# Moving three groups of loads in the queue of a one-core decoder layer

### What does this kernel compute?

```python
x = x + min_gru(rmsnorm(x, w_rms_mix), Wg, bg, Wv, bv, Wd, bd)
x = x + sliding_attn(rmsnorm(x, w_rms_attn), Wqkv, Wo)      # 16 heads, causal
x = x + glu_ffn(rmsnorm(x, w_rms_ffn), Wgate, Wup, Wout)    # silu(gate) * up, then Wout
# around it:
x = layernorm(x0 + x)
x = layernorm(x + cross_attention(x, ctx, mask, Wq, Wk, Wv, bv))
x = layernorm(x + experts(x, Wr, Wi, Wo))                   # 8 experts, the best 2 of each row
```

### What was edited?

Three groups of loads change place in the sync engine's queue, and gate, up and Wi change order among themselves. The second contexts (tiles 4 to 7) go right behind the third load of x. The experts' output weights go behind tile 0's scratch write. Wout goes behind tile 0's stack fetch.

```diff
@@ -301,11 +301,14 @@
             load(raw[:, R_XWV, :], xWv, "w_in_o")
             load(raw[:, R_WO, :], Wo, "w_in_o")
             load_x(2)
+            load_ctx(1)
             load_column(2, w_ffn, "w_col_f")
+            load(raw[:, R_WI:R_WI + EXPERTS, :], Wi.rearrange("e d h -> d e h"), "w_in_e")
+            load(raw[:, R_UP:R_UP + FF, :], Wup.rearrange("(n p) k -> p n k", p=P), "w_in_u")
             load(raw[:, R_GATE:R_GATE + FF, :], Wgate.rearrange("(n p) k -> p n k", p=P), "w_in_g")
-            load(raw[:, R_UP:R_UP + FF, :], Wup.rearrange("(n p) k -> p n k", p=P), "w_in_u")
-            load(raw[:, R_WI:R_WI + EXPERTS, :], Wi.rearrange("e d h -> d e h"), "w_in_e")
-            load(wmo_sb[:], Wmo.rearrange("e h d -> h e d"), "w_in_m")
+
+            def load_experts_out():
+                load(wmo_sb[:], Wmo.rearrange("e h d -> h e d"), "w_in_m")
 
             def load_out():
                 load(raw[:, R_OUT:R_OUT + FF, :], Wout.rearrange("p (n k) -> p n k", k=P), "w_in_out")
@@ -354,10 +357,10 @@
                 sp.wait_ge(S["moe_out"], k + 1)
                 sp.dma_start(out[k], x_all[:, k, 0:P]).then_inc(S["stored"], 16)
 
-            load_ctx(1)
             parts_save(0)
+            load_experts_out()
+            parts_stack(0)
             load_out()
-            parts_stack(0)
             parts_save(1)
             load_ctx(2)
             parts_stack(1)
```

### What did one profiled run look like?

The page is one execution under the profiler, slowest core; times in us unless marked ns, Lnnn a source line. Parts: engine busy times, 40 slices in busy tenths (PEclk is TensorE's granted clock), DMA queues, the critical chain, the costliest instruction groups (busy, mean ns, idle before and its releaser), DMA issues.

```text
span 224.2 us, 6948 instructions
## 1 busy us (share of the span) xinstructions
PE 207.9 (93%) x2170; PEld 173.5 (77%) x2170; DVE 184.0 (82%) x667; ACT 172.2 (77%) x663; POOL 140.7 (63%) x302
## 2 busy tenths in 40 slices
PE   7889999999999999999999999999998999998840
PEld 3569988998988799799778988798795898874310
DVE  3673775479879799987998999989997897999984
ACT  4799987986898796889699889986677867646730
POOL 5454545637568765777468766974648847548452
PEclk9999999999999999999999999999999999999997
DMA  4998645575732424002300464434560000000001
GB/s 101 258 263 196 175 112 127 142 163 115 178 110 52 105 55 108 0 7 49 108 1 16 107 165 107 121 99 107 139 151 7 6 24 15 16 0 1 12 24 35
DMA packets 33715, 20.05 MB, mean 89 GB/s; under 512 B 20496, under 2 KB 31248, under 8 KB 33680
## 3 DMA queue, kind: packets, MB, share of 16 engines
q1 hardware_dynamic: 32992, 19.35, 34.6%
q10 hardware_dynamic: 688, 0.26, 0.4%
HBM read 14.16 MB, written 5.24 MB: 87 GB/s over the span
## 4 chain that ended last, share of the span: by engine, by line
PE 57%; DVE 16%; ACT 9%; issue 7%; DMA 5%; SPq 4%; POOL 2%; POOLq 0%; DVEq 0%; ACTq 0%
PE ps L966 8%; PE ps L931 5%; PE ps L843 5%; PE ps L1048 5%; PE ps L898 4%; PE ps L920 4%; PE ps L989 4%; DMA k_stack<-qk_scratch 3%; PE ps L877 3%; PE ps L857 3%; PE ps L900 2%; DVE acc L2488 2%; PE ps L780 2%; PE ps L1029 2%; SPq L343 2%
## 5 line engine op out<-in xcount | busy, mean ns | idle before, releaser
L2373 DVE TENSOR_REDUCE neg_max<-ps 128x4 f32<-128x512 f32 x64 | 43.1, 677 | 4.9 <-PE ps L900 4.6
L1707 ACT ACTIVATE probs<-ps 128x512 f32<-128x512 f32 x64 | 38.5, 607 | 4.2 <-PE ps L920 3.9
L464 POOL TENSOR_TENSOR lrs<-mv,neghalf 128x1 f32<-128x1 f32 x48 | 26.6, 555 | 23.9 <-DVE mv L2418 8.4
L464 POOL TENSOR_TENSOR rs<-ss,neghalf 128x1 f32<-128x1 f32 x48 | 27.2, 569 | 21.3 <-ACT junk L1626 21.0
L966 PE MATMUL ps<-xT,guT 128*128 128x128 f32 x256 | 34.0, 276 | 0.0
L1048 PE MATMUL ps<-w_moe,y2T 128*128 128x512 f32 x64 | 32.6, 599 | 0.4 <-ACT terms L1786 0.4
L966 PEld LDWEIGHTS ps<-xT,guT 128*128 128x128 f32 x256 | 31.2, 192 | 0.3
L524 POOL TENSOR_SCALAR_AFFINE_SELECT probs<-probs 128x600 f32<-128x600 f32 x32 | 24.3, 760 | 7.5 <-ACT probs L1707 7.2
L898 PE MATMUL ps<-k_stack,q_stack 125*128 125x128 bf16 x256 | 24.9, 219 | 1.2 <-DMA k_stack<-qk_scratch 1.0
L920 PE MATMUL ps<-q_stack,k_stack 128*128 128x128 bf16 x256 | 24.8, 219 | 0.0
L920 PEld LDWEIGHTS ps<-q_stack,k_stack 128*128 128x128 bf16 x256 | 18.9, 99 | 3.8 <-issue 2.3
(11 more groups left out here) (156 smaller groups left out, 585.5 us busy)
## 6 DMA issues: line engine op xcount, KB each, us to landing
q_stack<-qk_scratch SPq DMA_DIRECT2D x48, 96.0 KB
k_stack<-qk_scratch SPq DMA_DIRECT2D x48, 96.0 KB
qk_scratch<-qk_parts SPq DMA_DIRECT2D x16, 192.0 KB, 2.7
ctx_sb<-in_ctx_dram SPq DMA_DIRECT2D x4, 256.0 KB, 3.7
qk_scratch<-qk_parts SPq DMA_DIRECT2D x16, 64.0 KB, 2.6
out_dram<-x_all SPq DMA_DIRECT2D x16, 64.0 KB, 1.6
x_all<-in_x_dram SPq DMA_DIRECT2D x2, 256.0 KB, 3.1
raw<-in_L_ffn_Wi_dram SPq DMA_DIRECT2D x1, 512.0 KB, 5.4
```

The lines of the kernel that those rows point to most:

```text
L464: nc.gpsimd.tensor_tensor(dst, src, neghalf[:], ALU.pow).then_inc(S[rsd], 1)
L1707: nc.scalar.activation(probs[:, b, n, :, :], view("probs", 4 * k + n), ACT.Exp, scale=HD ** -0.5).then_inc(S["att_p"], 1)
L2373: nc.vector.tensor_reduce(neg_max[:, b, QUARTER * n:QUARTER * n + QUARTER], view("scores", 4 * k + n), AX_X, ALU.max, negate=True).then_in ...
```

### What were the times without the change?

| what | value |
| --- | --- |
| time, median of 3 runs | 226.24 us (226.13 to 228.22) |
| the profiled execution, its time and its span | 226.2 us, 224.2 us |
| TensorE busy | 207.9 us (93%) |
| VectorE busy | 184.0 us (82%) |
| ScalarE busy | 172.2 us (77%) |
| GpSimd busy | 140.7 us (63%) |
| chain that ended last: TensorE, VectorE, ScalarE, DMA | 57%, 16%, 9%, 5% |
| queue of the sync engine: bytes, share of 16 DMA engines | 19.35 MB, 34.6% |

### Did it help?

Run time stayed within half a per cent, up by 0.36%.

The changed kernel takes 227.14 us (median of 22 runs, 226.23 to 229.15), the kernel before 226.38 us (22 runs, 225.67 to 228.22). The ratio is 1.0036, 95% interval 1.0021 to 1.0051: 0.8 us slower.

The account below looks back on a forecast made before the run. TensorE was taken as what the kernel lives on, though DMA engines are full until about 18 us. Shifts absorbed, the sum was 0 to 0.5 us gained of 226.24, 0.3 taken: 225.9 us, 8 in 10 between 224.0 and 227.6.

Parts of the forecast that it names:

- since the first scores run 3.8 us after the last fetch was issued, a delay of the fetch by 1 us should be absorbed: Tile 0's first scores at 24.30 us, last stack fetch issued at 20.16 us: either shift of the fetch should be absorbed.
- The size of that shift, 1 us for 256 KB more in front: Ahead of tile 0's fetch: 512 KB of experts' weights replace Wout's 256 KB, 1 us more at about 250 GB/s.
- The gain from early contexts: Turn of tile 4's context at 17.23 us: contexts loaded behind x come several us early, TensorE gains perhaps 0.1 us.
- Taking the 512 KB out of the way of the write: Tile 0's second scratch write, issued at 15.83 us, may land up to 0.5 us earlier without the experts' weights ahead.
- The way to the slow side that the prediction named: Wout delays tile 1's write and fetch 1 us or more; waits of 1 to 2 us in two tiles: 229 us.

Follow-up runs that it names:

- with 768 KB: Changed kernel with Wout put back between tile 0's write and its fetch, so 768 KB stand in front of the fetch; 227.91 us, 1.0076 of the kernel before.
- the kernel with early contexts and nothing in front: Changed kernel with the experts' output weights put back ahead of tile 0's scratch write, Wout still behind the fetch; 225.66 us, 0.9984 of the kernel before.
- The four kernels with early contexts and no wait: Experts' weights ahead of the write (0.9984); only early contexts and new order of Wi, up, gate (0.9981); weights in halves (0.9982); contexts alone moved (0.9970).

### Why was the prediction wrong?

Forecast were 225.9 us, 0.3 us gained; measured are 227.14 us, 0.8 us lost. The time lies inside the stated range of 224.0 to 227.6 us, but only because the range was wide: it went the other way, by a delay that the forecast held to be absorbed. The main cause: 512 KB of experts' output weights, put between tile 0's scratch write and its stack fetch, make the fetch land later than TensorE needs it. TensorE then stood still for 0.78 and 1.01 us before the first scores in two profiles of the changed kernel, and the first scores came 0.95 and 1.18 us later, counted from the turn of tile 0's first GRU result on TensorE (the GRU turn, ahead of every read of a moved load), than in kernels where TensorE waits neither for this fetch nor for the contexts. With these weights put back ahead of the write, and nothing else, the kernel took 225.66 us instead of 227.14 (the kernel before 226.25 us beside it, 226.38 us beside the changed one).

- **The step that failed: since the first scores run 3.8 us after the last fetch was issued, a delay of the fetch by 1 us should be absorbed.** The gap of 3.8 us was taken for slack, but the fetch itself fills it. The profile before had the rows that say so: in its chain of waits the last fetches of two later tiles take 3.79 and 4.00 us from issue to landing.

```profile
150.93 3.79 DMA k_stack<-qk_scratch
...
166.14 4.00 DMA k_stack<-qk_scratch
```

  Tile 0's last fetch was issued at 20.16 us; 3.79 to 4.00 us later is 23.95 to 24.16 us, and the scores ran at 24.30 us. The slack was 0.15 to 0.35 us at most (an estimate from these rows), and perhaps nothing: in both profiles of the changed kernel another 0.24 us passed between the landing and the scores. The prediction put the delay at 1 us, and this subtraction would have left most of it to be paid. In the changed kernel the last fetch took 4.68 and 4.92 us to land.
- **The size of that shift, 1 us for 256 KB more in front, was about right.** With none or 256 KB in front of the fetch the first scores did not wait for it; with 512 KB they came 0.95 and 1.18 us late (mean 1.06), with 768 KB, in one profile, 2.28 us late, 1.2 us more for the last 256 KB. As far as the intervals tell, the delay went to the end nearly whole: against the kernel with early contexts and nothing in front, 512 KB cost 1.2 us of the total time and 768 KB 0.0092 x 226.38 = 2.1 us.
- **The gain from early contexts was right in sign and too small, 0.1 us.** One execution showed no wait before the turn of tile 4's context. Two further profiles of the same kernel before showed 0.62 and 0.82 us of it, because the landing differs by execution: the contexts landed at 17.9 and 18.1 us there, at 17.2 us in the first (issued at 10.71 us, 6.5 us to landing), just ahead of the turn at 17.23 us. Moved alone, the contexts gave 225.74 us, 0.30% under the kernel before (0.07 to 0.52%), about 0.7 us. The four kernels with early contexts and no wait were 0.16 to 0.30% under the kernel before. So the change holds a gain of roughly 0.4 to 0.7 us, and as 0.8 us were lost in all, a loss of 1.2 to 1.5 us, somewhat more than the 0.95 and 1.18 us in the profiles; the loss won.
- **Taking the 512 KB out of the way of the write, put at up to 0.5 us, bought nothing that shows.** Counted from the GRU turn, the fetch, which waits for that write, began after 5.44 and 5.30 us in two profiles of the changed kernel and after 5.22 us in the first one of the kernel before. Two more of the kernel before had 5.94 and 6.18 us, but there the contexts landed late as well; with the contexts alone moved, and the weights still ahead of the write, it was 5.23 us. The DMA share from 14 to 16 us fell from 1.07 to 0.35: time in which the weights could have come for nothing was left unused.
- **The way to the slow side that the prediction named, Wout ahead of tile 1's write and fetch, is not what happened.** With Wout alone moved behind tile 0's fetch, tile 1's fetch began 1.14 us later after the GRU turn, but that kernel took 226.27 us, 1.0002 of the kernel before (0.9985 to 1.0019), and tile 1's first scores came 6.79 us after tile 0's in both. That delay was absorbed.
- **Where nothing could be gained:** the experts' weights cannot go behind the fetch either. Put there, they landed 25.4 us into the run, TensorE waited 2.62 us for them, and the kernel took 229.70 us.

In the changed kernel the issue of the last fetch lasts 0.37 us, and its landing comes 4.68 us after the start of the issue. The Trainium skill, "Perfetto Trace Analysis", section "Summary: the profiler window per engine type", says that a DMA instruction's interval on the issuing engine leaves out the movement of the data; the trace agrees.

The fetch came later the more stood ahead of it in its queue: the first scores were late by about 1.06 us with 512 KB and by 2.28 us with 768 KB. The Trainium skill, "DMA: Bandwidth & Descriptors", section "Queues, rings and completion order", says that each DMA engine consumes a queue's descriptors in the order of the ring, though a later one may finish its write before an earlier one. The runs are in keeping with that order, without proving it.

What stays open: whether it is the order in the queue or the shared DMA engines that delays the fetch. No run sent the weights through another queue, and one figure speaks for sharing too: with Wout issued right behind them, the experts' weights themselves landed 6.6 us after their issue, against 5.6 and 5.1 us without. Open is also how much slack the fetch has with 256 KB in front, between nothing and 0.35 us, and why the contexts land up to 0.9 us apart in executions of one kernel. The interval of the kernel with the contexts alone and those of the others with early contexts overlap, so which of them is the fastest is not settled.

### What carries over to other kernels?

The slack of a transfer is the first use minus its landing, not minus its issue; take the landing of the same transfer at another place of the chain of waits, and only what is left absorbs a delay. Put a large load where the queue would otherwise run empty (here ahead of a write whose data were not made yet), and not between a write and the fetch that depends on it, unless the fetch has the slack: here 256 KB in that place cost nothing that could be measured, 512 KB about 1.2 us. A wait that one profile does not show can be there in the next: where a reader runs within some tenths of the landing, look at a second execution.

### What had not been expected of the hardware

In the kernel before, the load of the second contexts, behind 512 KB of experts' weights, landed 6.80 and 7.24 us after the start of its issue in the two further profiles; these rows are of their chains.

```profile
11.09 6.80 DMA ctx_sb<-in_ctx_dram
```

```profile
10.85 7.24 DMA ctx_sb<-in_ctx_dram
```

The issue itself lasted 2.74 and 3.17 us, against 0.51 us where the same load stood behind x. Executions also differ at the start of the kernel, ahead of every read of a moved load: the GRU turn of tile 0 began between 12.33 and 13.01 us in the 12 profiles taken, and at 12.37 and 12.77 us in two of the changed kernel alone. That is nearly as much as the whole effect under study, so spans of single profiles could not have decided it.
